# A graph layer's counting and edge stages as straight code, with the scatter lists made ahead of the counting

### What does this kernel compute?

```python
deg = jnp.maximum(jnp.zeros((n,), x.dtype).at[dst].add(1.0), 1.0)
edge_weight = (deg[src] * deg[dst]) ** (-0.5)
edge_msg = jax.nn.relu(edge_attr @ W1e + b1e) @ W2e + b2e
messages = (x[src] + edge_msg) * edge_weight[:, None]
agg = jax.ops.segment_sum(messages, dst, num_segments=n)
combined = (1.0 + gin_eps) * x + agg
h = jax.nn.relu(combined @ W1n + b1n) @ W2n + b2n
out = h + x
out = out * jax.lax.rsqrt(jnp.mean(out * out, axis=-1, keepdims=True) + RMS_EPS) * rms_w
return _layernorm(x + out, axis=-1)
```

### What was edited?

Three things are done at once. The loops of the counting stage (TensorE, VectorE, ScalarE) and of the edge stage (TensorE, ScalarE) are written out in full, with constant indices and waits. The one-hot tiles of the counting get six slots in place of two. VectorE makes the scatter lists ahead of the counting and not behind the digits; for this the two small loads of the preceding targets (`dst_x`, column 0) go ahead of the zero fills on the sync engine's queue, ScalarE converts `dst_x` to `dst_f` before its counting, and TensorE turns `rows_b` before its counting. In the diff, "..." stands for lines that are moved unchanged.

```diff
--- before.py
+++ after.py
@@ -78,6 +78,7 @@
     DR = 4
     TEMPS = 8
     DRAIN = 7
+    HOT = 6
     XN_FREE = 20
     ROWS = (P - 1) // 16 * 16
     SKIP = 1000000.0
@@ -200,8 +201,8 @@
         lo_i = sb("lo_i", [P, T], i32)
         src_hi_i = sb("src_hi_i", [P, CW], i32)
         src_lo_i = sb("src_lo_i", [P, CW], i32)
-        oh_hi = sb("oh_hi", [P, 2, TB, HIGH], f16)
-        steps = sb("steps", [P, 2, TB, P], f16)
+        oh_hi = sb("oh_hi", [P, HOT, TB, HIGH], f16)
+        steps = sb("steps", [P, HOT, TB, P], f16)
         counting.close()
         summing = early.enter_context(ExitStack())
 
@@ -434,6 +435,11 @@
             sp.dma_start(src_x[ROWS:P - 1, LAST_P:T],
                          bass.AP(src.tensor, ROWS * T + LAST_P, [[T, P - 1 - ROWS], [1, T - LAST_P]])).then_inc(src_in, 16)
 
+            sp.wait_ge(dst_padded, 1)
+            for lo, hi in ((1, 1 + ROWS), (1 + ROWS, P)):
+                sp.dma_start(dst_x[lo:hi, 0:1], bass.AP(dst.tensor, lo * T - 1, [[T, hi - lo], [1, 1]]),
+                             allow_slow_non_contiguous=True).then_inc(before_in, 16)
+
             sp.wait_ge(zero_set, 1)
 
             def zero(first, last):
@@ -449,9 +455,6 @@
                          (rms_b[:, :], rms_w.rearrange("(o d) -> o d", o=1).partition_broadcast(P)),
                          (eps1[:, :], gin_eps.rearrange("(o d) -> o d", o=1).partition_broadcast(P))):
                 sp.dma_start(o, i).then_inc(wts_in, 16)
-            for lo, hi in ((1, 1 + ROWS), (1 + ROWS, P)):
-                sp.dma_start(dst_x[lo:hi, 0:1], bass.AP(dst.tensor, lo * T - 1, [[T, hi - lo], [1, 1]]),
-                             allow_slow_non_contiguous=True).then_inc(before_in, 16)
             for k, b2 in ((0, b2e), (1, b2n)):
                 sp.dma_start(bias_r[:, k, :], b2.rearrange("(o d) -> o d", o=1).partition_broadcast(3)).then_inc(bias_in, 16)
 
@@ -645,20 +648,21 @@
             act.wait_ge(high_turned, 1)
             act.activation(high_b[:, :], ps[2][0:BATCHES, :], ACT.Copy).then_inc(high_ready, 1)
 
+            act.wait_ge(dst_in, 48)
+            act.wait_ge(before_in, 32)
+            act.activation(dst_f[:, :], dst_x[:, :], ACT.Copy).then_inc(dst_set, 1)
             act.wait_ge(dst_cols, 1)
             act.wait_ge(iota_set, 1)
 
             def count_step(b, u):
-                s = u % 2
-                need(act, counted, b - 1)
+                s = u % HOT
+                need(act, counted, b - HOT + 1)
                 for j in range(TB):
                     act.activation(steps[:, s, j, :], iota_h[:, 0:P], ACT.Sign,
                                    bias=dst_step[:, bass.ds(at(b * TB + j), 1)]).then_inc(steps_ready, 1)
 
-            run(act, BATCHES, 2, count_step)
-            act.wait_ge(dst_in, 48)
-            act.wait_ge(before_in, 32)
-            act.activation(dst_f[:, :], dst_x[:, :], ACT.Copy).then_inc(dst_set, 1)
+            for b in range(BATCHES):
+                count_step(b, b)
             act.wait_ge(lengths_ready, 2)
             act.activation(dd[:, :], length[:, :], ACT.Sqrt).then_inc(dd_ready, 1)
             act.activation(fin_dd[:, :], fin_len[:, :], ACT.Sqrt).then_inc(dd_ready, 1)
@@ -700,7 +704,8 @@
             act.wait_ge(dd_scaled, 1)
             act.wait_ge(wts_in, 16 * WEIGHTS)
             take_inputs(0, 0)
-            run(act, BATCHES, SR, edge_step, tail=5, head=3, peel=1)
+            for b in range(BATCHES + 5):
+                edge_step(b, b)
             act.wait_ge(fin_summed, 1)
             act.activation(scaled[:, FIN_B % SR, FIN_J, :], ps[2][:, 0:D], ACT.Copy, scale=fin_dd[:, 0:1]
                            ).then_inc(fin_scaled, 1)
@@ -784,62 +789,9 @@
             dve.tensor_scalar(src_hi_i[:, :], src_x[:, :], 7, None, ALU.arith_shift_right)
             dve.tensor_scalar(src_lo_i[:, :], src_x[:, :], P - 1, None, ALU.bitwise_and).then_inc(src_parts, 1)
 
-            dve.wait_ge(iota_set, 1)
-            dve.wait_ge(dst_cols, 1)
-
-            def count_step(b, u):
-                s = u % 2
-                need(dve, counted, b - 1)
-                for j in range(TB):
-                    dve.tensor_scalar(oh_hi[:, s, j, :], iota_h[:, :], dst_hi[:, bass.ds(at(b * TB + j), 1)], None,
-                                      ALU.is_equal).then_inc(high_hot, 1)
-
-            run(dve, BATCHES, 2, count_step)
             dve.wait_ge(consts, 10)
             dve.tensor_copy(high_no[:, :], high_i[:, :])
-            dve.memset(bias[:, :, :, :], 0.0)
...
-
             dve.wait_ge(dst_set, 1)
             link(dve.tensor_copy(gidx[:, :], gidx_i[:, :]))
             here, before, after = dst_f[:, 1:T + 1], dst_f[:, 0:T], dst_f[:, 2:T + 2]
@@ -855,7 +807,6 @@
             dve.tensor_copy(rows_b[:, 1, :], start[:, T - 1:T].to_broadcast([P, P]))
             dve.tensor_copy(rows_b[:, 2, :], edge3[:, 0:1].to_broadcast([P, P])).then_inc(ends_ready, 1)
             dve.memset(cont[:, 0:1], 0.0)
-            dve.memset(sums[:, 1, TB - 1, :], 0.0)
             link(dve.scalar_tensor_tensor(sca_f[:, :], eqn[:, :], SKIP, here, ALU.mult, ALU.add))
             dve.tensor_copy(sca_i[:, :], sca_f[:, :])
             dve.wait_ge(ends_turned, 1)
@@ -879,6 +830,62 @@
             link(dve.scalar_tensor_tensor(fin_f[:, :], away[:, :], flag[:, 0:1], fin_no[:, :], ALU.mult, ALU.add))
             dve.tensor_copy(fin_i[:, :], fin_f[:, :]).then_inc(lists_ready, 1)
 
+            dve.wait_ge(iota_set, 1)
+            dve.wait_ge(dst_cols, 1)
+
+            def count_step(b, u):
+                s = u % HOT
+                need(dve, counted, b - HOT + 1)
+                for j in range(TB):
+                    dve.tensor_scalar(oh_hi[:, s, j, :], iota_h[:, :], dst_hi[:, bass.ds(at(b * TB + j), 1)], None,
+                                      ALU.is_equal).then_inc(high_hot, 1)
+
+            for b in range(BATCHES):
+                count_step(b, b)
+            dve.memset(bias[:, :, :, :], 0.0)
...
+            last.then_inc(digits_ready, 1)
+
+            dve.wait_ge(digits_ready, 1)
+            dve.memset(sums[:, 1, TB - 1, :], 0.0)
             dve.wait_ge(wts_in, 16 * WEIGHTS)
             link(dve.tensor_scalar(eps1[:, :], eps1[:, :], 1.0, None, ALU.add))
             dve.tensor_scalar(eps_sign[:, :], eps1[:, :], 0.0, 2.0, ALU.is_ge, ALU.mult)
@@ -1059,8 +1066,13 @@
                                     src_hi[:, :].rearrange("p (b j) -> p j b", j=TB)[:, j, :], ident[:, :])
             last.then_inc(high_turned, 1)
 
+            pe.wait_ge(ends_ready, 1)
+            for k in range(3):
+                last = pe.transpose(ps[3][:, k * P:(k + 1) * P], rows_b[:, k, :], ident[:, :])
+            last.then_inc(ends_turned, 1)
+
             def count_step(b, u):
-                s = u % 2
+                s = u % HOT
                 for j in range(TB):
                     pe.wait_ge(high_hot, at(b * TB + j + 1))
                     pe.wait_ge(steps_ready, at(b * TB + j + 1))
@@ -1071,7 +1083,8 @@
                                      start=first, stop=end)
                 last.then_inc(counted, 1)
 
-            run(pe, BATCHES, 2, count_step, peel=1)
+            for b in range(BATCHES):
+                count_step(b, b)
             pe.wait_ge(cnt_ready, 1)
             for c in range(HCH):
                 last = pe.transpose(ps[4 + c // 4][:, (c % 4) * P:(c % 4 + 1) * P], cnt[:, c * P:(c + 1) * P],
@@ -1123,15 +1136,12 @@
                 if live(b, BATCHES):
                     pick_counts(b, s, 1)
 
-            pe.wait_ge(ends_ready, 1)
-            for k in range(3):
-                last = pe.transpose(ps[3][:, k * P:(k + 1) * P], rows_b[:, k, :], ident[:, :])
-            last.then_inc(ends_turned, 1)
             pe.wait_ge(consts, 10)
             pe.wait_ge(bias_ready, 1)
             pe.wait_ge(lists_ready, 1)
             turn_inputs(0, 0)
-            run(pe, BATCHES, 2 * EB, edge_step, tail=1, peel=EA_TAIL // (2 * EB) + 1)
+            for b in range(BATCHES + 1):
+                edge_step(b, b)
             pe.wait_ge(summed, T)
             pe.matmul(ps[2][:, 0:D], same[:, :], sums[:, FIN_B % 2, FIN_J, :], start=True, stop=True
                       ).then_inc(fin_summed, 1)
```

More of the change, by code:

```diff
@@ L785, in _ @@
             dve.tensor_scalar(src_lo_i[:, :], src_x[:, :], P - 1, None, ALU.bitwise_and).then_inc(src_parts, 1)
+            dve.wait_ge(consts, 10)
+            dve.tensor_copy(high_no[:, :], high_i[:, :])
+            dve.tensor_copy(fin_no[:, :], fin_no_i[:, :])
+            dve.wait_ge(dst_set, 1)
+            link(dve.tensor_copy(gidx[:, :], gidx_i[:, :]))
+            here, before, after = dst_f[:, 1:T + 1], dst_f[:, 0:T], dst_f[:, 2:T + 2]
+            dve.tensor_tensor(new[:, :], here, before, ALU.not_equal)
@@ new lines, in _ @@
+            dve.tensor_tensor(cont[:, :], here, before, ALU.is_equal)
+            dve.tensor_scalar(far[:, :], gidx[:, :], -BIG, None, ALU.add)
```

(41 more changed lines are left out.)

### What does the profiler show before the change?

The page is one execution under the profiler, slowest core; times in us unless marked ns, Lnnn a source line. Parts: engine busy times, 40 slices in busy tenths (PEclk is TensorE's granted clock), DMA queues, the critical chain, the costliest instruction groups (busy, mean ns, idle before and its releaser), DMA issues. The chain is left out here.

```text
span 1654.0 us, 36467 instructions
## 1 busy us (share of the span) xinstructions
PE 1360.0 (82%) x8738; PEld 998.7 (60%) x8738; DVE 1265.9 (77%) x4446; ACT 1055.5 (64%) x3893; POOL 1305.9 (79%) x2150
## 2 busy tenths in 40 slices
PE   7995879788877787787887750899999999999993
PEld 4553657555555565555565530777777777777772
DVE  8999768656666666666666640599999999999997
ACT  8994344444434444434444431799999999999997
POOL 7777767777777777777777777289999899898987
PEclk9997889988899889888888875899999999999996
DMA  7888852222222222222222411547676766767663
GB/s 265 305 304 302 292 184 82 67 80 78 67 67 72 75 80 66 67 80 79 67 67 68 155 42 34 183 164 284 244 273 254 264 268 254 279 244 272 244 246 149
DMA packets 63865, 275.68 MB, mean 167 GB/s; under 512 B 17737, under 2 KB 20211, under 8 KB 39344
## 3 DMA queue, kind: packets, MB, share of 16 engines
q1 hardware_dynamic: 38354, 231.13, 37.7%
q0 software_dynamic: 25136, 43.60, 9.2%
q10 hardware_dynamic: 302, 0.20, 0.1%
HBM read 154.37 MB, written 128.19 MB: 171 GB/s over the span
## 5 line engine op out<-in xcount | busy, mean ns | idle before, releaser
L575 POOL DMA_INDIRECT agg_scratch<-scaled,sca_i x390 | 389.5, 999 | 126.1 <-issue 107.5
L568 POOL DMA_INDIRECT xs<-in_x,src_x x391 | 390.3, 998 | 120.2 <-issue 108.1
L697 ACT ACTIVATE scaled<-sums,dd 128x128 f32<-128x128 f32 x390 | 124.5, 390 | 437.6 <-DMA agg_scratch<-scaled,sca_i 437.6
L1091 PE MATMUL bank<-digits,picks 128*128 128x256 f16 x2744 | 374.0, 294 | 0.0
L609 POOL TENSOR_SCALAR xsc<-xn,rms 128x128 f32<-128x128 f32 x784 | 277.7, 371 | 89.1 <-issue 37.8
L921 DVE SCALAR_TENSOR_TENSOR sums<-sums,cont,bank 128x128 f32<-128x128 f32 x391 | 131.6, 337 | 269.0 <-issue 249.6
L1091 PEld LDWEIGHTS bank<-digits,picks 128*128 128x128 f16 x2744 | 289.8, 106 | 50.5 <-DVE picks L819 0.8
L819 DVE TENSOR_SCALAR picks<-highq,high_no 128x512 f16<-128x512 f16 x686 | 246.1, 360 | 17.5 <-DMA highq<-src_high_scratch 13.4
L1148 PEld LDWEIGHTS bank<-w2n,hn 128*128 128x128 f32 x1568 | 205.8, 191 | 70.5 <-issue 64.6
L1109 PE MATMUL bank<-eaT,w1e 64*128 64x512 f32 x196 | 128.2, 739 | 145.5 <-ACT eaT L669 145.4
L622 POOL TENSOR_SCALAR on<-z,neg_mean,rstd 128x128 f32<-128x128 f32 x568 | 246.0, 443 | 0.9 <-issue 0.9
(11 more groups left out here) (153 smaller groups left out, 2374.8 us busy)
## 6 DMA issues: line engine op xcount, KB each, us to landing
agg_scratch<-zeros SPq DMA_DIRECT2D x48, 1024.0 KB
xn<-in_x SPq DMA_DIRECT2D x48, 1024.0 KB, 8.8
out<-on SPq DMA_DIRECT2D x48, 1024.0 KB, 4.9
ag<-agg_scratch SPq DMA_DIRECT2D x47, 1024.0 KB, 6.8
highq<-src_high_scratch SPq DMA_DIRECT2D x24, 512.0 KB, 3.8
ea<-in_edge_attr SPq DMA_DIRECT2D x21, 512.0 KB
xs<-in_x,src_x POOLq DMA_INDIRECT x391, 2.7
agg_scratch<-scaled,sca_i POOLq DMA_INDIRECT x390, 2.2
```

What stands on the lines that cost most here:

```text
L568: pool.indirect_dma_start(out=xs[:, b % XS, j, :], out_offset=None, in_=x, in_offset=bass.IndirectOffsetOnAxis(ap=src_x[:, t:t + 1], axis= ...
L575: pool.indirect_dma_start(out=agg_rows, out_offset=bass.IndirectOffsetOnAxis(ap=sca_i[:, t:t + 1], axis=0), in_=scaled[:, b % SR, j, :], i ...
L1091: last = pe.matmul(ps[half][:, j * 2 * P:(j + 1) * 2 * P], picks[:, s, c, e:e + P], digits[:, c, :, :].rearrange("p d l -> p (d l)"), star ...
```

### How long did it take before?

| | before |
|---|---|
| median of 3 runs | 1653.6 us (1652.87 to 1654.33) |
| the profiled execution's own time | 1655.7 us |
| its span | 1654.0 us |
| TensorE busy | 1360.0 us (82%) |
| VectorE busy | 1265.9 us (77%) |
| ScalarE busy | 1055.5 us (64%) |
| GpSimd busy | 1305.9 us (79%) |
| share of the DMA engines, 30 to 120 us | 0.82 to 0.84 |

### What happened to the run time?

Slower: a run takes 0.57% more time than it did.

| | before | after |
|---|---|---|
| median | 1653.76 us (1652.87 to 1654.73, 8 runs) | 1662.66 us (1660.66 to 1665.72, 8 runs) |
| ratio to before, 95% interval | | 1.0057 [1.0046, 1.0068] |
| profiled execution: its time, its span | 1655.7 us, 1654.0 us | 1660.42 us, 1658.6 us |

The kernel became slower by 8.9 us. The profiled execution after is a little faster than the fastest of its timed runs, and the one before is 1.9 us above its median, so the two traces hold 4.6 us of the difference and not all of it.

The account below looks back on a forecast made before the run. The zero fills' end, then GpSimd's scatters and gathers at its own pace, were taken to bound the kernel. Only the fills' queue counted: 0 to 0.9 us gained, say 0.6, giving 1653.0 us, range 1649.0 to 1658.5.

Parts of the forecast that it names:

- no change that counts: Whole kernel: time within 0.2% of before, given a chance of 0.65, with 0.6 us gained as the point forecast.
- which chain sets the end: Edge stage: scatters start when the zero fill ends, run at GpSimd's 1.30 us a step; the node stage follows the last.
- what the counting gains: Counting stage: six slots and straight code may save some microseconds, which only become a longer wait for the zeros.
- the step that sized the zero fills: Sync engine's queue: first fill hardly moved, 0.91 us freed between second and third fill; 0 to 0.9 us gained.
- The slower case that it named: Edge stage: fetching longer code disturbs GpSimd's issue by 1%, 13 ns on 620 steps, adding 8 us; slower's chance 0.20.

### Why was the prediction wrong?

The prediction gave 1653.0 us with a range of 1649.0 to 1658.5 us, and no change that counts as the likeliest case. The kernel took 1662.66 us, against 1653.76 us before.

**Right: which chain sets the end.** The prediction read that the scatters start when the last zero fill lands, that GpSimd then steps at 1.30 us until the last scatter, and that the engines whose code is rewritten are off this path. For the work of these engines that held; what it missed, the fetching of their code, follows below. In eight kernels profiled here (before, after and six variants) the first scatter came at 216.9 to 235.9 us, and the span was always that time plus 1429.8 to 1432.2 us. GpSimd took 805.67 us from first to last scatter after the change and 805.58 us before.

**Hardly tested: what the counting gains.** The prediction said that any microseconds won in the counting, the digits and the lists would only lengthen the wait for the zeros. Little was won: TensorE made 361 products in the 60 us from 60 to 120 us before and after, and the first scaled tile was begun at 204.29 us instead of 205.03 us. The scatters waited for the zeros either way.

**Wrong: the step that sized the zero fills.** The prediction held that on the fills' queue only the two small loads moved, and summed 0 to 0.9 us gained. The loads did fit in front of the first fill, and the third fill did go out 0.84 us earlier. But the sum took the fills' own time as given, and that time grew: 41 fills took 182.45 us to issue instead of 176.61 us, and the first scatter slid from 223.20 to 228.81 us. The main cause of the slower kernel is that **TensorE's straight counting code has to be fetched by DMA while the zero fills run one behind the other**. Between 30 and 215 us the large instruction packets, of 16 KB, went from 3 to 10. A fill beside such a packet kept the next one waiting 5.5 us, where five waits in the same 20 us before the change took at most 3.7 us. With one fill in flight each delay is carried on to the end of the row. Four measurements show it:

- Straight counting code alone, put into the kernel before, cost 11.3 us (1666.59 against 1655.3 us). TensorE's code alone cost 7.7 us (1661.83 against 1654.15 us) with 9 large packets in the window; VectorE's and ScalarE's together left 3 large packets and cost nothing that can be told from zero (ratio 1.0008 [0.9998, 1.0017]).
- With the counting back in loops and the rest of the change kept, the large packets fell to 3 and 2.8 us of the loss were left.
- With two fills in flight, the kernels before and after took 1650.01 and 1649.84 us. The fetches were still there, 10 in the window, but the fills no longer ended last, and the cost was gone.
- Read fill by fill in the traces, the delay lies where the large packets lie. The kernel before took 5.51 us from one fill to the next for the three fills that had such a packet beside them, and 4.05 us on average for the other 37 of the long row (its first fill, which shares the queue with other loads, is left out). In the changed kernel these were 4.96 us for 13 fills, some packets lying across the border of two, and 4.00 us for 27; with TensorE's code alone straight, 5.85 us for 8 and 4.04 us for 32. The fills without a large packet were thus no slower than before, which also answers the rival that straight code on TensorE might slow the fills in some way other than by being fetched.

**The slower case that it named had the right source and the wrong victim.** The prediction's strongest way to slower was that fetching the longer code would disturb GpSimd's issue by 13 ns a step, to 1661 us. GpSimd's steps were untouched (805.67 us against 805.58 us); the victim was the serial row of fills ahead of them. That 1661 us lies close to the measured 1662.66 us is luck. Slower was given a chance of 0.20, too small, because the prediction looked for who issues slower and not for who waits on the same DMA engines. The row of fills ended 7.62 us after GpSimd was ready to scatter, so every microsecond added anywhere in the row was a microsecond of the kernel.

The Trainium skill's page "Runtime: NRT & Kernel Launch", section "Instruction fetch mechanics", says that a long program is streamed in 16 KiB blocks through a DMA queue of the sequencer's own, that the cost of passing from block to block is mostly hidden, and that kernels prefer full unrolling where possible. This case agrees on the size for TensorE's queue, q8 (0.16 MB in 10 packets), but on q14 the packets were of 8 KB (0.07 MB in 9). It also fits that the unrolled engines were not held up: the counting kept its pace. The fetches were not hidden from the neighbour, though: the fills paid.

**What stays open.** A large packet was not a fixed price. From 0 to 215 us the changed kernel and the one with straight counting alone both had 10 of them, against 3 before, but the first scatter moved by 5.6 us in the trace of the one and by 11.6 us in that of the other. Part of this lies ahead of the long row of fills: with straight counting alone one packet came at 27.4 us beside a fill and one at 41.6 us beside a load, and the row began 2.2 us later than before (44.36 against 42.14 us). In the changed kernel the first packet came at 39.3 us, when the queue was waiting 4.1 us for another write, and the row began no later (41.95 us). The rest of the difference is open. The 2.8 us that remain with the counting in loops belong to the order, the six slots or the straight edge stage; the pair with two fills says that they go through the fills as well, but no trace caught them. Why straight counting on all three engines cost 11.3 us, and TensorE's alone 7.7 us, is open too: the two intervals, 8.4 to 14.1 us and 5.1 to 10.6 us, overlap. How a fetch lengthens a fill inside the DMA engines is not shown, only that the fills beside fetches are the long ones. The Trainium skill's page "DMA: Bandwidth & Descriptors", section "Queues, rings and completion order", says that each DMA engine serves its queues in turn, a packet at a time; no run here shows that turn.

### To carry to other kernels

Before writing a loop out in full, look at what transfers run in the same microseconds and whether one of them is a serial chain that something waits for: code is DMA traffic too. Straight code on VectorE and ScalarE cost nothing that could be measured here, and on TensorE it cost 7.7 us, so undo it by engine before giving it up. A chain of one transfer at a time carries every disturbance to its end; two in flight took 5.3 us off the kernel before and made the time of the changed one insensitive to the fetches. The fetches still stretched the fills there (in the long row, 3.4 us from fill to fill beside a large packet and 2.9 us elsewhere, leaving out the first two, which share the queue with other loads), but the last fill was sent off by 164.3 us and the gathers ended at 216.6 us.

### What was not expected of the hardware?

- One 16 KB instruction packet beside a 1 MB fill lengthened the wait for that fill from 3.7 to 5.5 us, and to 5.8 us with straight counting alone; the kernel before shows the same at its own fetches (5.3 us). The packets took 0.3% of 16 engines over 185 us after the change: 0.003 x 16 x 185 us / 10 is an estimate of 0.9 us each, less than the delay of that fill.
- The spread of the runs grew with the change: 5.1 us from the fastest to the slowest (1660.66 to 1665.72), against 1.9 us before (1652.87 to 1654.73). The cause is open: the four runs with TensorE's counting straight spread by 6.7 us, but the four with all three engines' counting straight by only 1.7 us.
- With two fills in flight in the kernel before, the 160 gathers ended 1.4 us later (first scatter at 217.32 us without a wait, where the gathers had ended at 215.58 us and the usual gap is 0.30 us). In the changed kernel they ended 0.2 us earlier with two in flight (216.6 against 216.8 us), so one trace each does not show that the second fill in flight is the cause.
